# Token lists of an expert-choice layer: one pass before the layer, or a group of four experts at a time inside it

**Profiler page.** How to read it: one execution, slowest core, us unless ns; L and a number is a source line. 1 busy time by engine, 2 the same in 40 slices (tenths; PEclk the granted TensorE clock), 3 DMA queues, 4 the chain that set the end, 5 groups by cost and what they waited for, 6 DMA issues and landing times. The chain is left out here.

```text
span 4684.3 us, 132525 instructions
## 1 busy us (share of the span) xinstructions
PE 3107.4 (66%) x51577; PEld 2507.4 (54%) x51577; DVE 2298.4 (49%) x5549; ACT 1482.4 (32%) x3576; POOL 1725.9 (37%) x1636
## 2 busy tenths in 40 slices
PE   8699999971079916878887878886513146555655
PEld 8577777760069914555555555555412135444443
DVE  3466666666444475433344343436457899511111
ACT  0255555530034405333333333336200046311111
POOL 0244444414756601222222222220000035588887
PEclk9799999985589955777778777777855566687777
DMA  9400000001122233000000000003530000133332
GB/s 304 173 0 0 0 0 0 0 1 70 53 65 71 70 97 94 4 4 4 4 4 4 3 4 4 4 4 108 162 51 0 0 0 0 33 58 58 58 58 46
DMA packets 228244, 195.77 MB, mean 42 GB/s; under 512 B 70352, under 2 KB 197840, under 8 KB 226480
## 3 DMA queue, kind: packets, MB, share of 16 engines
q1 hardware_dynamic: 154192, 128.84, 9.5%
q0 software_dynamic: 50752, 46.50, 4.9%
q10 hardware_dynamic: 22944, 14.81, 1.1%
HBM read 110.33 MB, written 79.67 MB: 41 GB/s over the span
## 5 line engine op out<-in xcount | busy, mean ns | idle before, releaser
L1300 POOL TENSOR_TENSOR at_pr<-at_pr,at_inv 128x640 f32<-128x640 f32 x128 | 162.7, 1271 | 851.5 <-DVE at_inv L1519 851.5
L1437 ACT ACTIVATE at_pt<-at_bank 128x160 f32<-128x160 f32 x512 | 156.8, 306 | 891.1 <-PE at_bank L1359 891.1
L1359 PE MATMUL at_bank<-at_wv,at_xw 128*128 128x128 f32 x1024 | 328.7, 414 | 49.1 <-DVE wide_turned_rows L1527 48.0
L2173 PE MATMUL ffn_up<-ffn_xt,ffn_wu 128*128 128x324 f32 (+1 forms) x384 | 193.5, 665 | 235.7 <-DVE ffn_xt L2231 189.7
L2142 POOL DMA_INDIRECT out_dram<-ffn_y,ffn_at x192 | 304.9, 1588 | 64.0 <-issue 58.6
L2241 DVE TENSOR_TENSOR ffn_y<-ffn_yps,ffn_x 108x384 f32<-108x384 f32 x64 | 35.7, 558 | 527.1 <-DMA out_dram<-ffn_y,ffn_at 510.6
L1345 PE MATMUL at_bank<-at_kx,at_qm 32*32 32x30 f32 x16384 | 210.9, 200 | 105.6 <-issue 103.3
L1365 PE MATMUL at_bank<-at_pt,at_vb 32*32 32x40 f32 x16384 | 217.4, 238 | 71.0 <-issue 70.2
L2208 ACT ACTIVATE ffn_hid<-ffn_up,ffn_wu 128x324 f32<-128x324 f32 (+1 forms) x192 | 101.2, 530 | 491.3 <-PE ffn_up L2173 490.6
L1345 PEld LDWEIGHTS at_bank<-at_kx,at_qm 32*32 32x32 f32 x16384 | 179.7, 113 | 139.8 <-issue 114.7
L1359 PEld LDWEIGHTS at_bank<-at_wv,at_xw 128*128 128x128 f32 x1024 | 205.7, 250 | 88.2 <-issue 55.1
(11 more groups left out here) (286 smaller groups left out, 8244.2 us busy)
## 6 DMA issues: line engine op xcount, KB each, us to landing
tok_x<-in_patches_dram SPq DMA_DIRECT2D x98, 384.0 KB, 3.7
sorted_rows<-wide_turned_rows SPq DMA_DIRECT2D x11, 1056.0 KB, 14.3
ffn_x<-sorted_rows SPq DMA_DIRECT2D x88, 132.0 KB, 2.1
add_y<-token_out SPq DMA_DIRECT2D x18, 576.0 KB, 4.2
h_keep<-front_h SPq DMA_DIRECT2D x6, 1728.0 KB, 15.2
out_dram<-back_h ACTq DMA_DIRECT2D x6, 1728.0 KB, 16.6
expert_rows<-lg_xn SPq DMA_DIRECT2D x54, 192.0 KB, 2.1
ffn_wd<-in_ffn_wd_dram SPq DMA_DIRECT2D x32, 192.0 KB, 2.9
```

The costliest lines, as they stand in the source:

```text
L1300: pool.tensor_tensor(part, part, inv[:, :, j0:j0 + SB].unsqueeze(3).broadcast_to([P, 2, SB, WIN]), ALU.mult).then_inc(weighted, 1)
L1359: pe.matmul(V[n % 2], xw[u][:, GW * n:GW * (n + 1), :], wv[:, :], start=True, stop=True).then_inc(turned, 1)
L1437: act.activation(pt[n % GW][:, :, :, :].rearrange("p h a q -> p a h q"), PT[n % 2][:, :, :, 0:HOP], ACT.Copy).then_inc(turned_in, 1)
L2173: pe.matmul(up[c_ % 2][0:M, m, 0:N], wu[v % 2][:, m * P:m * P + M], xt[c_ % 2][:, :], start=True, stop=True).then_inc(upped, 1)
```

**Timings so far.**

| what | value |
|---|---|
| time, median of three runs | 4663.84 us |
| the profiled execution's own time / its span | 4686.04 / 4684.3 us |
| `choose_tokens`: the slots are written (VectorE, L1866) until | 3768.8 us |
| lists and row numbers ready, first index copy (L2224) | 4051.8 us |
| last scatter issued (POOL, L2142) | 4674.6 us |
| VectorE busy from 4180 to 4300 us | 15.07 of 120 us |
| GpSimd busy from 4180 to 4300 us | 96.79 of 120 us |

**Reference program.**

```python
    bs = B * S
    E = NUM_EXPERTS                                   # 32, in 8 groups of 4
    k = min(int(bs * C_CAP) // E, bs)
    ...
    Sm = jax.nn.softmax(h, axis=-1)
    G_ek, idx_ek = jax.lax.top_k(Sm.T, k)
    tokens = xf[idx_ek]
    tok_g = tokens.reshape(NUM_GROUPS, GROUP_SIZE, k, H)
    up = jnp.einsum('gjkh,ghf->gjkf', tok_g, W_up) + b_up[:, None, None, :]
    act = jax.nn.silu(up).reshape(E, k, D_FF)
    Eout = jnp.einsum('ekf,efh->ekh', act, W_down) + b_down[:, None, :]
    weighted = G_ek[..., None] * Eout
    y = jnp.zeros((bs, H), dtype=x.dtype).at[idx_ek.reshape(-1)].add(weighted.reshape(-1, H))
```

**Change tried.** The pass over all lists is gone. The expert layer now builds the lists of a group of four experts itself, in six chunks of 27 columns. Group 0 and half of group 1 come before the first unit; after that the chunks of later groups stand in units 0, 1, 2 (second half of the next group) and 5, 6, 7 (first half of the one after) of each group of eight. In each such unit VectorE does `mark_left` before `finish` and `mark_right` after the indices; TensorE does `collect` at the end of the unit. In unit 3 the list is copied out, in unit 4 it is stored to DRAM, loaded again, numbered and turned, in unit 5 kept as index. Inside the units the digits and column numbers to compare with are float32 in PSUM; before the first unit they are bf16 in SBUF. The weights of unit 4 are issued ahead of the store. Gathers run 3 units ahead; TensorE does `narrow` before `turn`; the `up` buffers are three single banks.

```diff
-def list_tokens(nc, slot, lists):
...
-def list_rows(nc, c, lists, index):
...
-def expert_choice_ffn(nc, c, index, rows, out):
+def expert_choice_ffn(nc, c, slot, lists, rows, out):
     H3 = NC // 2
     N = H3 * RC
     UPG = 2 * GE
-    XB = UPG
+    AHEAD = 3
+    UPB = 3
+    GROUPS = NE1 // GE
+    NCH = 6
+    FB = HALF // NCH
+    IDX = GE * NC
+    FIRST = 3
+    CHUNKS = {0: (3,), 1: (4,), 2: (5,)}
+    EARLY = {5: (0,), 6: (1,), 7: (2,)}
...
+        digits = s.ps("digits", [P, 512])
+        digit16 = digits[:, 0:HI * GE].rearrange("p (d e) -> p d e", e=GE)
+        column = digits[:, (HI + LO) * GE:(HI + LO) * GE + HALF]
+        digit41 = digits[:, HI * GE:(HI + LO) * GE].rearrange("p (d e) -> p d e", e=GE)
...
+        def chunks(i, c_):
+            for k in CHUNKS.get(c_, ()) if group(i + 1) else ():
+                yield i + 1, k
+            for k in EARLY.get(c_, ()) if group(i + 2) else ():
+                yield i + 2, k
...
         @block.sync
         def _(sp):
+            sp.wait_ge(primed, 3)
+
+            def store(g):
+                sp.wait_ge(found_in, g + 1)
+                for a in range(2):
+                    for e in range(GE):
+                        r0 = a * HI * GE
+                        dst = lists[a, bass.ds(GE * g + e, 1), :].rearrange("o (d l) -> (o d) l", l=LO)
+                        sp.dma_start(dst, found[r0 + e:r0 + HI * GE:GE, e, :]).then_inc(stored, 16)
+                sp.wait_ge(stored, 16 * 2 * GE * (g + 1))
+                for a, t in enumerate((q[0:IDX, :], f[0:IDX, :])):
+                    for e in range(GE):
+                        src = lists[a, bass.ds(GE * g + e, 1), 0:CAP].rearrange("o (n r) -> (o n) r", r=RC)
+                        sp.dma_start(t[e * NC:(e + 1) * NC, :], src).then_inc(loaded, 16)
+
             def one(i, c_):
...
+                if c_ % 2 == 0:
+                    v = c_ // 2
+                    u = v % 2
+                    wait_for(sp, downed, UPG * i + c_ - 2)
+                    sp.dma_start(wu[u][:, :], c["ffn1_wu"][bass.ds(i * P, P), :]).then_inc(w_in[u], 16)
+                    sp.dma_start(wd[u][:, :], c["ffn1_wd"][bass.ds((i * GE + v) * P, P), :]).then_inc(w_in[u], 16)
+                if c_ == 4 and group(i + 1):
+                    store(i + 1)
+            store(0)
             run(sp, one)
...
+            def collect(g, k):
+                n = NCH * g + k
+                pe.wait_ge(left_in, n + 1)
+                pe.wait_ge(owner_in, n + 1)
+                pe.wait_ge(right_in, n + 1)
+                if k == 0:
+                    wait_for(pe, found_in, g)
+                for b in range(FB):
+                    last = pe.matmul(acc[:, 0:GE * LO], left[k % 2][:, b, :, :].rearrange("p a k -> p (a k)"),
+                                     right[k % 2][:, b, :, :], start=(k == 0 and b == 0),
+                                     stop=(k == NCH - 1 and b == FB - 1))
+                last.then_inc(product, 1)
+
+            def turn_index(g):
+                pe.wait_ge(numbered, 6 * (g + 1))
+                pe.transpose(ips[0:RC, 0:P], f[:, :], c["ident"][:, :]).then_inc(index_ps, 1)
...
             def one(i, c_):
                 widen(i, c_)
                 nxt, before = unit(i, c_, 1), unit(i, c_, -1)
+                if before:
+                    narrow(*before)
                 if nxt:
                     turn(*nxt)
-                if before:
-                    narrow(*before)
-
+                for g, k in chunks(i, c_):
+                    collect(g, k)
+                if c_ == 4 and group(i + 1):
+                    turn_index(i + 1)
...
+            def mark_left(g, k, d, of):
+                n, u = NCH * g + k, k % 2
+                if k == 0:
+                    divide(g)
+                part = slice(k * FB, (k + 1) * FB)
+                wait_for(dve, owner_in, n - 1)
+                wait_for(dve, left_in, n - 1)
+                dve.tensor_tensor(hot[u][:, :, :, :], hi[:, part, :].unsqueeze(2).broadcast_to([P, FB, HI, GE]),
+                                  d.unsqueeze(1).broadcast_to([P, FB, HI, GE]), ALU.is_equal).then_inc(hot_in, 1)
+                wait_for(dve, product, n - 1)
+                dve.wait_ge(hot_in, n + 1)
+                dve.tensor_tensor(left[u][:, :, 1, :], hot[u][:, :, :, :].rearrange("p f d e -> p f (d e)"),
+                                  of[:, part].unsqueeze(2).broadcast_to([P, FB, HI * GE]), ALU.mult).then_inc(left_in, 1)
+
+            def mark_right(g, k, d):
+                u = k % 2
+                part = slice(k * FB, (k + 1) * FB)
+                dve.tensor_tensor(right[u][:, :, :, :], lo[:, part, :].unsqueeze(2).broadcast_to([P, FB, LO, GE]),
+                                  d.unsqueeze(1).broadcast_to([P, FB, LO, GE]), ALU.is_equal).then_inc(right_in, 1)
...
+            def one(i, c_):
+                k = UPG * i + c_
+                dve.wait_ge(turned, k + 1)
+                wait_for(dve, upped, D1C * (k - 1))
+                dve.tensor_copy(xt[c_ % 2][:, :], xps[:, 0:N]).then_inc(xt_in, 1)
+                for g, n in chunks(i, c_):
+                    mark_left(g, n, digit16, column)
+                before = unit(i, c_, -1)
+                if before:
+                    finish(*before)
+                if c_ == 3 and group(i + 1):
+                    gather_found(i + 1)
+                if c_ == 5 and group(i + 1):
+                    keep_index(i + 1)
+                ahead = unit(i, c_, AHEAD)
+                if ahead:
+                    indices(*ahead)
...
+                for g, n in chunks(i, c_):
+                    mark_right(g, n, digit41)
+                if c_ == 4 and group(i + 1):
+                    number(i + 1)
+
+            for k in range(NCH):
+                mark(0, k)
+            gather_found(0)
+            mark(1, 0)
+            number(0)
+            keep_index(0)
+            for c_ in range(AHEAD):
                 indices(0, c_)
+            mark(1, 1)
+            mark(1, 2)
             run(dve, one)
             finish(GROUPS - 1, UPG - 1)
...
-            list_tokens(nc, slot, lists)
-        list_rows(nc, c, lists, index)
-        expert_choice_ffn(nc, c, index, expert_rows, out)
+            expert_choice_ffn(nc, c, slot, lists, expert_rows, out)
```

More of the change, by code:

```diff
@@ L2017 @@
 WE = WU + D1C
-def list_rows(nc, c, lists, index):
[L2022 to L2027, removed]
-        block = s.block()
-        @block.sync
-        def _(sp):
-            for a, t in enumerate((q, f)):
-                for m in range(2):
-                    half = slice(m * (NE1 // 2), (m + 1) * (NE1 // 2))
-                    sp.dma_start(t[:, m, :], lists[a, half, 0:CAP].rearrange("e (n r) -> e n r", r=RC))\
-                      .then_inc(loaded, 16)
-        @block.vector
-        def _(dve):
-            n = [0]
-            def link(ins):
-                n[0] += 1
-                ins.then_inc(step, 1)
-                dve.wait_ge(step, n[0])
-            dve.wait_ge(loaded, 16 * 4)
-            link(dve.tensor_copy(qi[:, :, :], q[:, :, :]))
-            link(dve.tensor_scalar(odd[:, :, :], qi[:, :, :], 1, None, ALU.bitwise_and))
-            link(dve.tensor_scalar(qi[:, :, :], qi[:, :, :], 1, None, ALU.logical_shift_right))
-            link(dve.tensor_copy(q[:, :, :], odd[:, :, :]))
-            link(dve.scalar_tensor_tensor(out=f[:, :, :], in0=f[:, :, :], scalar=float(B), in1=qi[:, :, :],
-                                          op0=ALU.mult, op1=ALU.add))
-            link(dve.scalar_tensor_tensor(out=f[:, :, :], in0=q[:, :, :], scalar=float(HALF * B), in1=f[:, :, :],
-                                          op0=ALU.mult, op1=ALU.add))
-            dve.wait_ge(turned, 1)
-            link(dve.tensor_copy(index[0:RC, :].rearrange("p (m k) -> p m k", m=2), ps[0:RC, :, 0:R]))
-        @block.tensor
-        def _(pe):
-            pe.wait_ge(step, 6)
-            for m in range(2):
-                last = pe.transpose(ps[0:RC, m, 0:R], f[:, m, :], c["ident"][0:R, 0:R])
-            last.then_inc(turned, 1)
-def expert_choice_ffn(nc, c, index, rows, out):
+def expert_choice_ffn(nc, c, slot, lists, rows, out):
     H3 = NC // 2
@@ L2079, in expert_choice_ffn @@
         wd = [s.sb(f"wd{u}", [P, D1C * E]) for u in range(2)]
-        at = [[s.sb(f"at{u}_{r}", [RC, 1], U32) for r in range(H3)] for u in range(XB)]
-        x = [s.sb(f"x{u}", [RC, H3, XG]) for u in range(XB)]
+        at = [[s.sb(f"at{u}_{r}", [RC, 1], U32) for r in range(H3)] for u in range(UPG)]
+        x = [s.sb(f"x{u}", [RC, H3, XG]) for u in range(UPG)]
         xt = [s.sb(f"xt{u}", [P, N]) for u in range(2)]
@@ L2084, in expert_choice_ffn @@
         y = [s.sb(f"y{u}", [RC, H3, E]) for u in range(2)]
-        up = [s.ps(f"up{u}", [P, D1C, 512]) for u in range(2)]
-        xps, yps = s.ps("xps", [P, 512]), s.ps("yps", [P, 512])
+        iota16, iota41, nf32 = s.sb("iota16", [P, HI]), s.sb("iota41", [P, LO]), s.sb("nf32", [P, HALF])
```

(160 more changed lines are left out.)

7 lines of the change are left out of this document (removed).

**After the run.** The kernel now needs 1.0% less time.

| | before | after |
|---|---|---|
| time, median of four runs each, us | 4665.08 | 4616.47 |
| ratio, with its 95% interval | 1 | 0.9897 (0.9876 to 0.9919) |
| span of the profiled execution, us | 4684.3 | 4623.2 |
| slots written, us from the start | 3768.8 | 3765.2 |
| first index copy, us from the start | 4051.8 | 3820.3 |

(An expert chooses 20,736 / 32 = 648 tokens, not 324 as the text on the reference says; 324 rows are one unit.)

The account below looks back on a forecast made before the run. The prediction took a closed circle of VectorE and TensorE, about 14 us per chunk unit, to bound the layer in place of GpSimd's 9.6; 219 us saved less 203 added made 16 us less, 4648 us, range 4570 to 4735.

Parts of the forecast that it names:

- The saving up front: Between the slots and the first index copy: of 283 us only group 0's lists stay, so 219 us go.
- the 64 us that were to stay: Group 0's lists ahead of the layer: six chunks of 6 us, setup 5, sum 4, store and load 5 each, landing and numbering.
- The closed circle: VectorE and TensorE in a chunk unit: low digits, collect, widen, narrow, finish and indices in turn, about 14 us against 9.6.
- The price of the layer: List work in the expert layer: 31 us more a group, 195 us for 6.3 groups, plus 8 us later scatters; 203 us.
- the three units of the hand-over: Units 3 to 5 of a group: store, load and numbering, some 15 us, make about 38 us of three units, against 29.
- The later start: Scatters in the expert layer start later, adding about 8 us.
- the net: Whole kernel: 219 us saved less 203 us added, 16 us less.
- The feared way to a slower kernel: TensorE at its lower clock all through the circle: 16 us per chunk unit, some 80 us more in all, 4730 us.
- The digits in PSUM: VectorE's low digits in a chunk unit: 4428 elements read against PSUM take 4.7 us.

**Why the prediction was right, and which terms were off.**

A unit is half an expert's list (324 of its 648 rows), 64 units in all. Each group of four experts is eight units, and six of them carry a chunk of list work (VectorE's high digits `mark_left` and low digits `mark_right`, TensorE's sum `collect`). From low digits to low digits that makes five turns of the circle described below, of one unit each, and one stretch of three units in which a finished list is handed over (copied out, stored to DRAM, loaded, numbered).

**What the measured outcome comes from.** The kernel became 1.0% faster (4665.08 to 4616.47 us) because the lists of 28 of the 32 experts left the path ahead of the expert layer: from the slots (the tokens' places in the lists) to the first row index 55 us pass in place of 283, 228 us less. Most of it is lost again in the layer, which grew from 632.5 to 802.9 us, 170 us more. It grew because of the order in which VectorE and TensorE take the list work, and only in small part because of the work: with the low digits marked ahead of `finish`, the same instructions in another order, the layer took 665.8 us and the kernel 0.960 of the time before; with the list work in the units left out it took 638.4 us and 0.952. So some 137 of the 170 us hang on the order, 27 on the work itself, and 6 stay without it.

**The saving up front** was put at 219 us and measured 228. The six chunks of the first group took 5.4 us each where 6 were assumed. Of the 64 us that were to stay, 19 were left for the store, the load, landing and numbering, and these took 12.8: the issue of the store took 5.0 us as assumed, that of the load 2.7 where 5 were assumed, and the rest 5.1 where 9 were left.

**The closed circle** was foreseen: the next low digits wait for `finish` (VectorE's scaling of the results), that for `narrow`, that for `widen`, that for the chunk's sum, and that for the low digits. The prediction put a turn of the circle at 14 us; the chain of waits shows 13.5: low digits 4.7, sum 3.85, `widen` 1.9, `narrow` 2.0, finish and indices with the gaps 1.0. That is 3.8 us more than the 9.7 us at which GpSimd had set the pace.

**The price of the layer was the term off in size.** It was put at 203 us (31 us a group for 6.3 groups, and a start of the scatters 8 us later), and measured 170. A group of eight units took 102.3 us (from low digits to low digits of its sixth unit, 4002.65 to 4104.97) where 8 x 9.69 = 77.5 had been, so 24.8 us more. The difference of 6 us a group is mostly two parts: a turn of the circle costs 13.4 us on the average of a group and not 14, five times, and the three units of the hand-over take 35.4 and not 38 us. The later start was right: the first scatter came 32.1 us behind the first index in place of 24.9, 7 us later. So the net was forecast at 16 us less and came out at 49 in the medians (58 by the two terms of the profiles). The mechanism was right and the time lay inside the range, but the forecast was a small difference of two large terms: the saving was 9 us larger and the price 33 us smaller than put. These errors are together more than twice the 16 us, and as large the other way they would have made the kernel slower, so that the sign came out as forecast owes something to luck; the chances given, 0.54 for faster and 0.38 for slower, said as much.

**The feared way to a slower kernel** was TensorE at its lower clock (1.2 GHz, half of 2.4) all through a turn of the circle, 16 us a turn and 4730 us in all. It did not come in the turns: the granted clock was 0.50 of 2.4 GHz while the sum ran, 3.85 us behind a wait of 5.5 us, and 0.93 for `widen` and `narrow` behind it. It came once a group behind the hand-over's wait, where `widen` took 3.60 us (clock 0.50 from 4097.3 to 4100.7 us) and `narrow` 3.0. But the clock was closer to the matter than the prediction had it. With the sum put one unit later, out of the circle, the clock was 0.51 while `widen` ran, which then took 3.5 us in place of 1.9, and 43 us of the layer were won where 110 had been expected. Here the term behind the wait could not be taken out at its full length, for the next one then ran at the low clock.

**The digits in PSUM** (float32 there; before the first unit bf16 in SBUF), a part of the change that the prediction took only for its cost, do two things. They keep GpSimd free: its scatters took 1.60 us and its gathers 1.02, while with bf16 digits in SBUF those issued during a comparison or product took 2.76 and 2.35 on average. And they lengthen the circle, since the low digits take 4.75 us in place of 2.46. Place and type were changed together, so which of the two does it was not shown. In the changed order the second weighs more (digits in SBUF: 0.973 of before, in PSUM 0.990); once the circle is open, with the low digits ahead of `finish`, the first does, though by little (0.965 in SBUF and 0.960 in PSUM, with intervals that just overlap).

**What to carry to other kernels.**

Work that is moved into the idle time of an engine is not free when that engine takes its work in order: draw the circle engine A, engine B, engine A over one turn of the loop, and place the new work so that no result of the turn waits behind it; here swapping two blocks on VectorE was worth three times the whole change (ratios to before 0.990 and 0.960). Judge an operand's place and type (here float32 in PSUM or bf16 in SBUF) only after that, for the better choice differed with the order. Where a forecast is a small difference of two large terms, give the range by the errors of the terms.

**What the runs showed of the hardware that was not expected.**

VectorE's `TENSOR_TENSOR` with both inputs in SBUF (bf16, in the run with the digits there) held up GpSimd's indirect DMAs that were issued while it ran: a gather issued 0.36 us into a comparison of 2.46 us took 2.97 us in place of 1.00, a scatter issued 0.27 us into a product of 1.96 us took 3.13 in place of 1.6, so each was longer by most of the overlap. Scatters issued just before such an instruction began kept their time, all but one (1.66 us on the average of 22, 2.76 for the 40 issued while one ran). With one input in PSUM (float32) the same comparisons, longer by themselves, left scatters as they were, as in the changed kernel:

```profile
4002.65 4.76 DVE L2174 TENSOR_TENSOR ffn_right<-ffn_lo,ffn_digits 128x4428 bf16<-128x4428 bf16 x1
4003.35 1.62 POOL L2014 DMA_INDIRECT out_dram<-ffn_y,ffn_at  x1 [2.46 <-issue]
4005.28 1.60 POOL L2014 DMA_INDIRECT out_dram<-ffn_y,ffn_at  x1 [0.30 <-issue]
```

The Trainium skill's page "SBUF — State Buffer", section "Who interferes with whom", says that a VectorE instruction with at most one SBUF input, outside the two-port modes, does not contend with GpSimd; the trace agrees, with scatters of 1.60 us. The same section says that an instruction with two SBUF inputs contends with a GpSimd instruction that reads SBUF; the 2.97 us for 1.00 agree if an indirect DMA reads its row numbers in SBUF that way, which no run here shows. It also reports a probe in which `tensor_tensor` did not stall DMAs issued by GpSimd, and infers a reason for that; for these indirect DMAs the measurement differs, 2.97 us for 1.00, and decides.

TensorE's clock followed the place of the wait and not the operation: the six matmuls of `widen` took 1.9 us behind other work (granted clock 0.93) and 3.5 behind 3.9 us of idle (0.51), and the 27 of `collect` took 3.85 us behind 5.5 us of idle (0.50) and 2.1 behind other work (1.00, in the run with the sum a unit later). The Trainium skill's page "TensorE: Matmul & The Clock Gate", section "Loop structure matters more than you think", says that a loop with a long wait ahead of its matmuls runs them cold; these rows agree.
